# Folding a short causal convolution into the projection ahead of it, in a two-layer macaron kernel

**Profiler page.** The page is one execution under the profiler, slowest core; times in us unless marked ns, Lnnn a source line. Parts: engine busy times, 40 slices in busy tenths (PEclk is TensorE's granted clock), DMA queues, the critical chain, the costliest instruction groups (busy, mean ns, idle before and its releaser), DMA issues.

```text
span 285.1 us, 4509 instructions; the slowest of 8 cores (280.9 to 285.1 us)
## 1 busy us (share of the span) xinstructions
PE 244.0 (86%) x1398; PEld 195.0 (68%) x1398; DVE 186.7 (65%) x490; ACT 146.6 (51%) x297; POOL 138.6 (49%) x124
## 2 busy tenths in 40 slices
PE   8598989774475876988999999995899999899995
PEld 6486877652131424754856999994898988798894
DVE  2627466547999978999997464355486673965223
ACT  1446554695354883587942644542942356414440
POOL 2005865339844567439740455462235537620651
PEclk9969997997959586699999999999599999999999
DMA  3842951054242460533200000000000000000001
GB/s 75 297 113 58 274 207 43 2 129 131 75 110 78 103 159 37 110 93 95 75 0 0 3 2 0 0 3 0 0 2 0 3 0 2 2 0 0 2 0 37
DMA packets 9511, 16.55 MB, mean 58 GB/s; under 512 B 1288, under 2 KB 2832, under 8 KB 9360
## 3 DMA queue, kind: packets, MB, share of 16 engines
q1 hardware_dynamic: 9488, 16.27, 20.7%
HBM read 15.94 MB, written 0.33 MB: 57 GB/s over the span
## 4 chain that ended last, share of the span: by engine, by line
PE 54%; DVE 17%; issue 9%; DMA 8%; ACT 6%; POOL 5%; SPq 0%; ACTq 0%; DVEq 0%; POOLq 0%
PE y L749 14%; PE flow L674 9%; PE flow L675 8%; PE flow L676 8%; DVE decay L1149 7%; DMA bc_sb<-bc_dram 5%; PE misc L727 3%; DVE scan L1156 3%; POOL scan L1244 2%; DMA stage<-split_dram 2%; POOL val L1235 2%; ACT decay L963 1%; PE m_c L798 1%; PE misc L674 1%; PE m_c L690 1%
## 5 line engine op out<-in xcount | busy, mean ns | idle before, releaser
L1235 POOL TENSOR_TENSOR val<-val,spread_w 128x512 f32<-128x512 f32 x56 | 71.8, 1289 | 68.4 <-ACT spread_w L880 50.4
L674 PE MATMUL flow<-xt_hi,w_hi 128*128 128x256 f32 x240 | 80.0, 333 | 2.6 <-DVE val L1076 1.5
L676 PE MATMUL flow<-xt_hi,w_lo 128*128 128x256 f32 x240 | 69.3, 289 | 0.0
L675 PE MATMUL flow<-xt_lo,w_hi 128*128 128x256 f32 x240 | 69.2, 289 | 0.0
L1076 DVE TENSOR_TENSOR val<-val,flow 128x512 f32<-128x512 f32 x56 | 38.2, 686 | 46.5 <-POOL val L1235 33.0
L749 PE MATMUL y<-val,w_down 128*128 128x256 f32 x240 | 61.2, 382 | 0.9 <-DVE val L1076 0.7
L674 PEld LDWEIGHTS flow<-xt_hi,w_hi 128*128 128x128 f32 x240 | 47.6, 198 | 8.1 <-issue 3.2
L1244 POOL TENSOR_TENSOR scan<-dtu,bc_sb 128x512 f32<-128x512 f32 x32 | 40.0, 1272 | 20.4 <-PE m_c L798 10.6
L798 PE MATMUL m_c<-scan,const 128*128 128x512 f32 x64 | 39.4, 731 | 11.9 <-DVE scan L1156 11.9
L675 PEld LDWEIGHTS flow<-xt_lo,w_hi 128*128 128x128 f32 x240 | 47.5, 198 | 1.1 <-issue 0.5
L676 PEld LDWEIGHTS flow<-xt_hi,w_lo 128*128 128x128 f32 x240 | 47.1, 196 | 0.0
(11 more groups left out here) (150 smaller groups left out, 291.3 us busy)
## 6 DMA issues: line engine op xcount, KB each, us to landing
bc_sb<-bc_dram SPq DMA_DIRECT2D x32, 256.0 KB, 3.8
stage<-split_dram SPq DMA_DIRECT2D x15, 256.0 KB, 5.0
w_down<-down_dram SPq DMA_DIRECT2D x1, 1152.0 KB, 8.9
w_down<-down_dram SPq DMA_DIRECT2D x1, 768.0 KB, 9.0
sel<-sel_dram SPq DMA_DIRECT2D x1, 288.0 KB, 6.8
stage<-split_dram SPq DMA_DIRECT2D x1, 264.0 KB, 6.4
proj<-proj_dram SPq DMA_DIRECT2D x1, 257.5 KB, 4.6
x<-x_dram SPq DMA_DIRECT2D x2, 128.0 KB, 4.8
```

What stands on the lines that cost most here:

```text
L674: nc.tensor.matmul(out, w[0], xs[0], start=True, stop=False)
L675: nc.tensor.matmul(out, w[0], xs[1], start=False, stop=False)
L676: return nc.tensor.matmul(out, w[1], xs[0], start=False, stop=True)
L1235: tt(v, v, spread_of(s), ALU.mult).then_inc(cb_pool, 1)
```

**Old kernel.**

| | before |
|---|---|
| time, median of 3 runs | 286.32 us (285.5 to 286.45) |
| time of the profiled execution | 286.92 us |
| span of its slowest core | 285.1 us |
| TensorE busy | 244.0 us (86%) |
| VectorE busy | 186.7 us (65%) |
| ScalarE busy | 146.6 us (51%) |
| GpSimd busy | 138.6 us (49%) |
| granted TensorE clock of that core, mean | 0.916 |

**Computes.**

```python
x = x + 0.5 * moe0(layernorm(x))
x = x + mamba(layernorm(x))                      # the block that is changed
x = x + 0.5 * moe0(layernorm(x))
x = x + 0.5 * moe1(layernorm(x))
x = x + fourier_attention(layernorm(x))
x = x + 0.5 * moe1(layernorm(x))

# mamba, for one sequence: T = 512, D = 128, INNER = 256, 4 taps, 16 states
xz = x @ W_in.T                                  # W_in: 512 x 128
x_in, z = xz[:, :256], xz[:, 256:]
x_pad = pad(x_in, 3 rows of zeros in front)
xc[t, e] = sum_j conv_w[e, j] * x_pad[t + j, e] + conv_b[e]
u = silu(xc)
dt_lo, B, C = split(u @ W_xproj.T)
dt = softplus(dt_lo @ W_dt.T + b_dt)
h = h * exp(dt * A) + dt * B * u                 # a scan over t, for each of the 16 states
y = sum over states of h * C + u * D_skip
return (y * silu(z)) @ W_out.T
```

**Modification.** Four copies of the in-projection's weights, each scaled for one tap, are made once, on GpSimd, and split into high and low parts like the other weights. The in-projection then sums in PSUM a bias row (a high and a low product with a row of ones) and the products of four shifted views of the input; the input's buffer has three more columns in front, which hold the end of the span before. The activation reads PSUM directly. `x_in`, its copy on ScalarE and the `m_conv` steps are gone, the taps come by a broadcasting load ahead of the first load of down weights, and the table `PLAN` is made anew for all the chains. `bias_cols` moves into the buffer of the attention block.

```diff
 # m_in on TensorE
                     for h in range(HALVES):
-                        at = COL["in"] + (h if k == "m_in" else HALVES + h) * P
-                        ins = mm3(misc[:, h * W:(h + 1) * W], weights(at), xs_of(s))
+                        out = misc[:, h * W:(h + 1) * W]
+                        if k == "m_z":
+                            ins = mm3(out, weights(COL["in"] + (TAPS * HALVES + h) * P), xs_of(s))
+                            continue
+                        cols = slice(h * P, (h + 1) * P)
+                        nc.tensor.matmul(out, bias_hi[:, cols], ones_row[:, :], start=True, stop=False)
+                        nc.tensor.matmul(out, bias_lo[:, cols], ones_row[:, :], start=False, stop=False)
+                        for j in range(TAPS):
+                            w_j = weights(COL["in"] + (j * HALVES + h) * P)
+                            shifted = xt_hi[:, s.set, j:j + W], xt_lo[:, s.set, j:j + W]
+                            nc.tensor.matmul(out, w_j[0], shifted[0], start=False, stop=False)
+                            nc.tensor.matmul(out, w_j[0], shifted[1], start=False, stop=False)
+                            ins = nc.tensor.matmul(out, w_j[1], shifted[0], start=False,
+                                                   stop=j == TAPS - 1)
                     ins.then_inc(misc_full, 1)
 # ScalarE
                     act.wait_ge(w_loaded[s.t % STAGES], 16 * (s.t // STAGES + 1))
+                    if s.t == IN_CHUNK:
+                        act.wait_ge(taps_ready, 1)
+                        nc.scalar.activation(by_taps(w_hi), by_tap, ACT.Copy)
+                        nc.scalar.activation(bias_hi[:, :], conv_bias, ACT.Copy)
+                        hi, staged = hi[:, TAPS * INNER:], staged[:, INNER:]
...
-                elif k == "m_in":
-                    act.wait_ge(misc_full, s.misc + 1)
-                    at = TAPS - 1 + SPAN_STARTS[s.span]
-                    nc.scalar.activation(x_in[:, :, at:at + W], two(misc), ACT.Copy).then_inc(misc_free, 1)
...
                 elif k == "m_u":
-                    act.wait_ge(tap_done, HALVES * TAPS * (s.span + 1))
-                    nc.scalar.activation(tanh_u, conv[(TAPS - 1) % 2], ACT.Tanh, scale=0.5) \
+                    act.wait_ge(misc_full, s.in_full)
+                    nc.scalar.activation(tanh_u, two(misc), ACT.Tanh, scale=0.5) \
                         .then_inc(tanh_ready, 1)
 # VectorE
+                    if s.t == IN_CHUNK:
+                        tt(by_taps(w_lo), by_tap, by_taps(w_hi).bitcast(f32), ALU.subtract)
+                        tt(bias_lo[:, :], conv_bias, bias_hi[:, :].bitcast(f32), ALU.subtract)
+                        hi, lo, staged = hi[:, TAPS * INNER:], lo[:, TAPS * INNER:], staged[:, INNER:]
                     tt(lo, staged, hi.bitcast(f32), ALU.subtract).then_inc(lo_dve, 1)
...
-                elif k == "m_conv":
-                    j = s.t
-                    at = SPAN_STARTS[s.span] + j
...
-                    for h in range(HALVES):
-                        src, dst = conv[(j + 1) % 2][:, h, :], conv[j % 2][:, h, :]
-                        taken = x_in[:, h, at:at + W], conv_w[:, h, j:j + 1]
-                        if j == 0:
-                            ts(dst, *taken, conv_b[:, h, :], ALU.mult, ALU.add).then_inc(tap_done, 1)
-                        else:
-                            dve.wait_ge(tap_done, HALVES * (TAPS * s.span + j - 1) + h + 1)
-                            stt(dst, *taken, src, ALU.mult, ALU.add).then_inc(tap_done, 1)
...
                 elif k == "m_u":
                     dve.wait_ge(tanh_ready, s.span + 1)
-                    stt(u[:, s.span], tanh_u, 1.0, conv[(TAPS - 1) % 2], ALU.add, ALU.mult) \
+                    stt(u[:, s.span], tanh_u, 1.0, two(misc), ALU.add, ALU.mult) \
                         .then_inc(u_ready, 1)
+                    dve.wait_ge(u_ready, s.span + 1)
+                    dve.sem_inc(misc_free, 1)
 # GpSimd
+                if k == "w_split" and s.t == IN_CHUNK:
+                    pool.wait_ge(w_loaded[s.t % STAGES], 16 * (s.t // STAGES + 1))
+                    pool.wait_ge(taps_loaded, 32)
+                    tt(by_tap, by_tap, chunk(s.t)[2][:, 0:INNER].unsqueeze(1).to_broadcast([P, TAPS, INNER]),
+                       ALU.mult).then_inc(taps_ready, 1)
 # SyncE, ahead of the first load of down weights
+            sp.dma_start(by_tap, taps_dram[0:TAPS].partition_broadcast(P)).then_inc(taps_loaded, 16)
+            sp.dma_start(conv_bias, taps_dram[TAPS:TAPS + 1]).then_inc(taps_loaded, 16)
```

More of the change, by code:

```diff
@@ L35 @@
 PAIR_ORDER = (tuple(range(PAIRS[0])), (SHARED_PAIR,) + tuple(range(EXPERTS)))
-CHUNKS, COL, _at = [], {}, 0
+CHUNKS, COL, _at, _src = [], {}, 0, 0
 for _name, _w in [("r", 2 * EXPERTS)] + [(("pair", 0, k), 2 * PAIR * P) for k in PAIR_ORDER[0]] + \
@@ L41 @@
     COL[_name] = _at
+    _grown = _w if _name != "in" else (TAPS + 1) * INNER
     if _name != "r":
-        _from = CHUNKS[-1][1] if CHUNKS else 0
-        CHUNKS.append((_from, _at + _w))
-    _at += _w
+        _from = (CHUNKS[-1][1], CHUNKS[-1][3]) if CHUNKS else (0, 0)
+        CHUNKS.append((_from[0], _at + _grown, _from[1], _src + _w))
+    _at += _grown
+    _src += _w
 SPLIT_COLS = _at
@@ L50 @@
 STAGES = 4
-STAGE_COLS = max(b - a for a, b in CHUNKS)
+STAGE_COLS = max(b - a for _, _, a, b in CHUNKS)
 CALLS = ((0, 0), (0, 1), (0, 0), (1, 0), (0, 1), (1, 1), (1, 0), (1, 1))
@@ L60 @@
 FLOW_BANKS = 3
-XT_SETS = 4
+XT_SETS, HALO = 4, TAPS - 1
 WARM_STEPS, WARM_PRODUCTS = 14, 5
 PLAN = {
[29 rows of a table removed]
[L96 to L100, removed]
[6 rows of a table removed]
-    "pairs": (21, 29, 49, 35, 53, 58, 32, 36, 52, 47, 68, 76, 45, 57, 66, 73, 77, 83, 62, 74, 90, 87, 96, 102,
[21 rows of a table removed]
-    "warm": (0, 1, 2, 4, 7, 8, 10, 12, 16, 24, 38, 42, 147, 199),
[29 rows of a table added]
+    "split": (15, 11, 13, 25, 21, 23, 29, 24, 27, 44, 37, 40, 67, 60, 64, 82, 73, 76, 99, 71, 80, 86, 104, 94,
+        97, 111, 100, 107, 143, 120, 135, 146, 134, 142, 173, 144, 161, 213, 243, 258, 261, 272,
+        278, 337, 471),
+    "setup": (153, 477, 480, 491, 499, 502),
+    "warm": (0, 1, 2, 4, 7, 9, 12, 28, 33, 35, 61, 92, 132, 188),
+    "spread": (46, 48, 53, 54, 57, 59, 68, 69, 74, 77, 87, 90, 127, 129, 131, 133, 155, 157, 159, 160, 163,
[6 rows of a table added]
+    "pairs": (18, 39, 50, 43, 55, 58, 26, 45, 56, 47, 66, 75, 30, 49, 62, 65, 70, 79, 63, 78, 81, 84, 98, 102,
[21 rows of a table added]
 }
@@ L166, in mamba_steps @@
     m = norm_steps(span) + [Step("m_in", span=span)]
-    m += [Step("m_conv", span=span, t=t) for t in range(TAPS)]
     m += [Step(k, span=span) for k in ("m_u", "m_xp", "m_dt", "m_sp", "m_sp2", "m_z")]
@@ L238, in engines_of @@
         loads = s.t + STAGES < len(CHUNKS)
+        if s.t == IN_CHUNK:
+            return ("sp", "pool", "act", "dve")
         return ("sp",)[0:loads] + ("act", "pool" if split_on_pool(s.t) else "dve")
@@ L268 @@
     "set_w": ("pe", "act", "dve"), "set_b": ("pe", "act"), "set_v": ("dve",),
-    "m_in": ("pe", "act"), "m_z": ("pe", "act", "dve"), "m_conv": ("dve",), "m_u": ("act", "dve"),
+    "m_in": ("pe",), "m_z": ("pe", "act", "dve"), "m_u": ("act", "dve"),
     "m_xp": ("sp", "pe", "act"), "m_sp": ("act",),
@@ L362, in number @@
             assert s.span == norms[s.no]
-            turn = xt_no[s.span]
+            s.turn = turn = xt_no[s.span]
+            assert s.turn != 1 or s.span == 0 or (0, 1) in xt_at
             s.set = 2 * s.span + turn % 2
@@ L408, in number @@
             s.set, s.xt_ready = xt_at[s.span, turn_of(s)]
-        if s.kind == "m_conv":
-            s.in_copied = in_at[s.span]
+        if s.kind == "m_u":
+            s.in_full = in_at[s.span]
         if s.kind == "a_pow":
@@ L428, in macaron_kernel @@
 def macaron_kernel(nc, x_dram, split_dram, down_dram, proj_dram, xproj_dram, wdt_dram, wout_dram,
-                   vec_dram, bias_dram, const_dram, sel_dram, bc_dram, out_dram):
+                   vec_dram, taps_dram, bias_dram, const_dram, sel_dram, bc_dram, out_dram):
     f32, r32, bf16, u32 = mybir.dt.float32, mybir.dt.float32r, mybir.dt.bfloat16, mybir.dt.uint32
@@ L455, in macaron_kernel @@
         wout = sb("wout", [P, HALVES, DIM])
-        vec = sb("vec", [P, HALVES, TAPS + STATES + 3])
-        conv_w, a_log = vec[:, :, 0:TAPS], vec[:, :, TAPS:TAPS + STATES]
-        conv_b, b_dt, d_skip = (vec[:, :, TAPS + STATES + j:TAPS + STATES + j + 1] for j in range(3))
+        vec = sb("vec", [P, HALVES, STATES + 2])
+        a_log = vec[:, :, 0:STATES]
+        b_dt, d_skip = (vec[:, :, STATES + j:STATES + j + 1] for j in range(2))
         a_exp, a_neg = sb("a_exp", [P, HALVES, STATES]), sb("a_neg", [P, HALVES, STATES])
@@ L476, in macaron_kernel @@
         xn = sb("xn", [P, 2, TILES, DIM])
-        xt_hi, xt_lo = sb("xt_hi", [P, XT_SETS, W], r32), sb("xt_lo", [P, XT_SETS, W], r32)
+        xt_hi = sb("xt_hi", [P, XT_SETS, HALO + W], r32)
```

(63 more changed lines are left out.)

**After the run.** New time over old: 1.0671, so slower.

The change made the kernel slower. It took 305.99 us (median of 6 runs, 304.26 to 307.24) against 286.33 us before, a ratio of 1.0671 with a 95% interval of 1.0647 to 1.0694, that is 19.2 us more. The profiled execution took 305.14 us; the span of its slowest core is 303.3 us against 285.1 us.

What follows compares the result with a forecast made beforehand. It took TensorE as the fuller engine around the first convolution and VectorE around the second, inside the scan. The sum was 286.3 - 3.8 + 1.0 + 0.8 = 284.3 us, range 279.0 to 290.5 us.

Steps and rivals of the forecast that it cites:

- The time of one product: In-projection: each of 22 added TensorE products per span takes 0.21 us, as in the old in-projection, about 4.6 us per span.
- stays as long: First span, projection to activation: loses the copy and the convolution (4.4 us), gains 4.6 us of products, so its length holds.
- the idle TensorE time of the scan: First span: takes up most of the delay that the added products cause to expert products, leaving 1.0 us.
- The whole 3.8 us comes off: Second span: VectorE is the limit, TensorE has 3.84 idle us in ten, so products fit mostly beside the scan, saving 3.8 us.
- Weight preparation, 0.8 us: Done once: tap scaling about 2.6 us on GpSimd, 768 more columns subtracted about 1.4 us on VectorE; 0.8 us charged.
- The strongest way to the other side: First span's 4.6 us paid in full, second span's products hold the scan's state sums back by 2 us: 289.9 us.

**Why the prediction was wrong.**

It forecast 284.3 us, with 290.5 us as the upper bound, and the kernel took 305.99 us. The main cause has two parts of about the same size, and the prediction had priced neither. The fold itself, that is the convolution made on TensorE, costs 9.2 us: with all of its work, but the steps of each engine in the order of the kernel before, the kernel took 295.43 us against 286.2 us. The other 10.1 us come with the table of places that was made anew: the same work in the new order takes 305.5 us. This split holds for the folded work; the old work in the new order took 311.54 us, so the two parts do not add up in any sequence.

**The time of one product.** The 22 added products of a span were put at 0.21 us each, from a row of the in-projection. That is the time at the lower level of TensorE's clock (0.50 granted); elsewhere in the same traces such products follow each other at 0.12 us. The Trainium skill, page "TensorE: Matmul & The Clock Gate", section "Wait — 56ns, not 53.3ns?", has the start-to-start time as the columns over 1.2 GHz when cold and over 2.4 GHz plus some 2.5 ns when warm; worked out for 256 columns, an estimate, that is 0.213 and 0.109 us. The trace agrees at the lower level, with 0.21 us; at the upper one it shows 0.12 us, about a tenth more. By luck the lower clock ruled where it mattered: the first in-projection ran wholly at it and took 7.16 us, 5.9 us more than the 1.3 us of the old six products, where 4.6 us were forecast. The difference is in the bias rows: in each half the first product of a row of ones, and the first one behind the pair, took 0.51 us each.

**First span: the chain from in-projection to activation "stays as long", and the idle TensorE time of the scan takes up most of what the products push back.** This step failed most, inside the fold. In the kernel before the copy and the convolution did run between in-projection and activation, but beside 7.8 us of other TensorE work, most of it expert products, that stood in that place anyway. Both ended together: the activated `u` was ready at 53.5 us, and the projection that reads it began at 53.8 us. Moved to TensorE, the convolution stands in a row with those products. With the fold in the old order `u` was ready 7.2 us before the projection read it, and the projection came 9.7 us later than in the kernel before, 2.9 us of it from ahead of the mamba block. The prediction charged 1.0 us for this. Leaving 22 of 28 products per span out of the changed kernel brought the projection 6.0 us forward and the time 6.7 us down. With 22 more products in the first span of the kernel before, and nothing else changed, the in-projection took 2.9 us longer, 2.2 to 2.9 us of that stood at every later event, and the time rose by 4.4 us (2.1 to 5.7 us by the interval). The later idle time of TensorE did not help, for what came late was the chain that the scan waits for.

**"The whole 3.8 us comes off" in the second span.** VectorE was indeed the limit there, but the products beside the scan are not free. Put into the second span of the kernel before, 22 products alone cost 4.6 us: ScalarE waits 5.71 us in place of 2.11 us for them at the step that reads them, with the scan's decays behind it in its order, and VectorE's busy time from 80 to 90 us falls from 9.61 to 6.23 us. In the folded kernel the reading step stands later and waits 2.02 us, but the scan's state sums stand behind the 28 products, and GpSimd waits 5.77 us for them in place of 1.86 us. With the fold in the old order the stretch from the first span's projection to the block's first output product, in which the second span's convolution stood, takes 54.6 us against 55.6 us: 1.0 us came off and not 3.8 us. Which of the waits takes the rest was not tried.

**Weight preparation, 0.8 us.** The tap scaling was sized about right (2.82 us, where 2.6 us were forecast). VectorE's share was not: in the changed kernel its subtractions for this chunk took 3.1 us in place of some 0.9 us, 2.2 us more where 1.4 us were forecast, 1.5 us of them for the bias row, and ScalarE's high parts had no term. The effect was missed by more: with the fold in the old order the first mixture of experts ended 2.9 us late. While GpSimd scaled the taps, a VectorE subtraction of two columns took 1.85 us in place of 0.16 us, a small conversion behind it took 0.92 us in place of 0.17 us beside GpSimd's next product, the next expert weights were split 2.0 us late, and TensorE stood without work for 2.36 us. The Trainium skill, page "SBUF — State Buffer", section "SBUF: two separate sides", says that a VectorE operation with two inputs in SBUF and a GpSimd operation that reads SBUF share a pair of ports: the one that starts first takes it for the whole instruction, and the other one blocks. The trace agrees, as the subtraction ended when the scaling did. These 2.0 us hang on where that run had the scaling; in the changed kernel it stands later, and the subtraction took 0.16 us.

**The order of the steps.** The change replaced the whole table of places, and the prediction has no term for it. It costs 10.1 us on the folded work. 5.4 us are lost in the first 47 us, where there is no convolution yet: on ScalarE the activation of the first expert pair stands behind a copy that waits 6.54 us for TensorE, TensorE later waits for that activation for 1.6 us, and its clock is at the lower level from 22 to 32 us, where it was at the upper one before. Putting that single step back moved the end of the first mixture from 46.5 to 41.5 us. In the time only 2.1 us of it remained (303.41 us), with ranges that overlap. The new order also takes 49.3 us where the old one takes 47.0 us between the outputs of the two spans. What makes up the rest of the 10.1 us is open.

The strongest way to the other side that was named, the first span's products paid in full and the second's holding back the scan's state sums, is close to what happened inside the fold, but its 289.9 us had 0.8 us for the preparation and nothing for the order.

**What to carry to other kernels.**

Before moving work to an engine that is idle for part of a stage, look at what ran beside the work at its old place: here a chain on VectorE that ended together with the TensorE products next to it delayed nothing by itself, and nearly all of its products' time was paid once it stood in TensorE's own order. Where a reader of the longer result waits in the order of a third engine, price also what stands behind that reader, and what stands behind the products themselves. And treat a new order of steps as a change of its own: run the new work in the old order first, since here this alone divided 19.2 us into some 9 and 10.

**What the hardware showed that was not expected.**

TensorE's granted clock can stay low through a long busy stretch. With the fold in the old order, from 46 to 57 us (busy us and instructions of TensorE, its weight loads, VectorE, ScalarE and GpSimd; then the granted clock, the DMA share and GB/s):

```profile
46.00:57.00 11.00, 10.16 (x42) 8.48 (x43) 2.11 (x5) 2.04 (x5) 2.10 (x2) 0.53 0.12 29
```

TensorE was busy for 10.16 of 11 us, 7.2 us of it with the 28 products, and had the lower level almost throughout. In the kernel with 22 plain products added at the same place, the clock was back from 0.50 to a mean of 0.83 within the stretch from 46 to 48 us, 2 to 3 us into its products. What in the folded products kept it low was not tried. At 0.12 us for each, an estimate, the 28 products would have taken 3.4 us in place of 7.16 us.

Two operations on a single partition took long for their size. The first of the two bias products took 0.52 us on average where full ones took 0.39 to 0.42 us. The subtraction of the bias row, 1 by 256, took 1.50 us on VectorE, where that of 128 by 256 right behind it took 0.41 us. But GpSimd ran beside it; the time lines of GpSimd and of VectorE in the changed kernel:

```profile
37.83 1.84 POOL L1268 TENSOR_TENSOR val<-val,spread_w 128x512 f32<-128x512 f32 x1 [0.74 <-ACT val L923]
```

```profile
38.45 1.50 DVE L1023 TENSOR_TENSOR bias_lo<-work,bias_hi 1x256 fp32r<-1x256 f32 x1
```

GpSimd's product ended at 39.67 us, having taken 1.84 us where such a product takes 1.3 us on average, and the subtraction ended 0.28 us behind it. This looks like the stretched subtraction of two columns and not like a price of the single row; no run has it with GpSimd idle.
